# Eight-core attention + FFN layer: constant rows written by memsets, all early loads on one queue, and part of the strip copies issued by ScalarE

## The chip, the cores and the metric

One Trainium2 chip, all 8 cores, one program per core, no communication between them. The metric is the device time of the slowest core in microseconds (us). A launch counts as one measurement.

## The reference, cut to what matters

```
x = x + layernorm(attention(layernorm(x)))      # x: 4 x 1024 x 256
x = x + layernorm(ffn(layernorm(x)))
attention: c_q = x W_DQ^T; q = c_q W_UQ^T; c_kv = x W_DKV^T (64 wide); k = c_kv W_UK^T; v = c_kv W_UV^T
           16 heads of 16; scores = q k^T / 4, causal; softmax; context; W_O and bias
ffn:       signed Hadamard transform; up and gate (256 -> 1024); silu(gate) * up; signs; Hadamard; down (1024 -> 256)
```

## The kernel before, in words

Two cores share one of the four batches: each takes half of the 1024 queries (512 rows, in 4 chunks of 128) and computes keys and values for all 1024 tokens (4 chunks `a` = 0 to 3 of 256 tokens). All weights and x are f32; the score products run in bf16 with q and k split in three parts, high, middle and low ("hi", "mid", "low").

The steps of one chunk are: `x load` (256 KB), `ln1 sums` (VectorE), `ln1 root` (GpSimd), `ln1 norm` (VectorE), `xt` (TensorE transposes, line 1233), `xt copy` (ScalarE), `ckv` (line 1243), `ckv copy`, `q` (1255), `k` (1271), `v` (1282). TensorE needs `id load` for `xt`, `wdkv` for `ckv`, the folded `wq` (line 1213, from `uq load`, 512 KB, then `wq copy`) for `q`, and `kv load` (256 KB, W_UK and W_UV) for `k` and `v`. Each q or k chunk is then split: `hi` (ScalarE, line 956), `mid` (VectorE, 1064 and 1066), `low` (GpSimd, 894). A part that is ready is copied by DMA into six strips of 16 partitions of `q_stack` or `k_stack`, so that one matmul over 96 partitions sums the six products of the parts: those are the `strips` steps, 3 DMAs for a high part, 2 for a middle one, 1 for a low one (line 820). They are all issued by SyncE (SP), which waits on `part_ready` before each.

For a chunk of queries, `sa` (lines 1302 to 1309) computes all scores once, and `row` (VectorE, line 1074) takes their row maxima; `join`, `mt`, `max hi`, `max rest`, `max cast` and `max low` turn the maxima into three bf16 rows per head, and `max load` (SP, line 827) puts them into partitions 96 to 98 of `q_stack`. `st` (line 1328) computes the scores again, transposed, over 99 partitions: partitions 96 to 98 of `k_stack` hold ones, so the product subtracts the maximum. `exp` (ScalarE, line 987), `pv` (1347), `wo` (1357) and the FFN (`x2t` 1363, `had` 1372, `gu` 1387, `dn` 1399) follow. Beside this, GpSimd mixes W_down for the Hadamard fold (`mix`, line 876, 12 steps, after `d load`, 1 MB), and TensorE folds it (`wd`, 1222).

The ones are a load: `ones load` on ScalarE's queue, one DMA for each of the three partitions (line 930), 32 KB each, from an input `ones`.

The order on every engine is fixed when the program is built. A list scheduler (`Plan`) holds a cost for each step (`took`, `transfer`), due times (`WINDOWS`, `MIX_FROM` and the other constants) and the order of the first loads (`EARLY`); each engine then executes its list in order, and waits on semaphores. `LATER` loads wait for the last x chunk by SP's own wait (`x_waited`, line 784). `WARM_UP` puts matmuls on a tile of zeros (line 1206) ahead of chosen TensorE steps: 41 in all. Before, the first loads stand on two queues: SP has x 0, x 1, mask, h, x 3, x 2, kv; ScalarE has id and wdkv, uq, ones.

```
if kind == "ones load":
    for r in range(KM - KS):
        act.dma_start(k_stack[KS + r:KS + r + 1], ones[r:r + 1], max_dma_last_dim=2048).then_inc(ones_loaded, 16)
```

Of the kernel before, what the change touches and what calls it, by code (L numbers as in the profile page):

```python
# [91 lines left out]
STAY = 976.9
SLACK = {"PE": 38.0, "ACT": 155.0, "DVE": 5.0, "Pool": 4.0, "SP": 2237611528000.0, "FFN": 1000000000.0}
# [6 lines left out]
WARM_UP = {("xt", 0): 18, ("xt", 1): 1, ("xt", 2): 7, ("ckv", 3): 1, ("k", 0, 0): 4, ("k", 1, 0): 3, ("q", 1, 0): 6, ("wq",): 1}  # L100
# [6 lines left out]
NOT_BEFORE = ("mix", "signs", "signed", "w load", "g load", "s load", "s spread", "o load", "xr load", "d load")  # L107

LATER = ("s load", "o load", "xr load", "w load", "g load", "d load")
# [118 lines left out]
def took(op):  # L228
# [23 lines left out]
    if kind in BY_QUERIES:  # L252
# [53 lines left out]
def follows(op):  # L306
# [42 lines left out]
    if kind in ("q", "ckv"):  # L349
        return [("xt copy", a)] + [("wq copy",) if kind == "q" else ("id load",)]  # L350
# [1130 lines left out]
```

## Time and profile before

| | us |
|---|---|
| median of 3 runs (164.67 to 168.18) | 164.92 |
| profiled execution | 164.63 |
| span of its slowest core (core 7), first to last instruction | 162.8 |
| TensorE / VectorE / ScalarE / GpSimd busy in that span | 148.3 / 103.6 / 70.7 / 46.4 |

The time of the profiled execution is 1.8 us above the span; this part is before the first and after the last instruction. TensorE's busy time counts the matmuls on zeros too.

### The profile page before, as it was taken

To read this page: it belongs to the slowest core of one execution; us is meant where nothing else is said; L and a number is where in the kernel's file an instruction comes from. 1 tells how busy PE (TensorE), PEld (TensorE's weight loads), DVE (VectorE), ACT (ScalarE), POOL (GpSimd) and SP (SyncE) were. 2 spreads that over 40 slices of the span, in tenths; PEclk is the share of its full clock that TensorE was granted. 3 is DMA by queue.
4 is the path that set the end of the run, shared out by engine and by line. 5 is a ranking of instruction groups with operands and counts; after the bars stand their busy time and mean duration, and the time that the engine had idled before them with its cause. 6 is when DMAs were issued, how large, how long until landed. Compare 5 with 4: busy or idle time off the path is not lost.

```text
span 162.8 us, 4632 instructions; the slowest of 8 cores (158.3 to 162.8 us)
## 1 busy us (share of the span) xinstructions
PE 148.3 (91%) x1869; PEld 117.5 (72%) x1869; DVE 103.6 (64%) x253; ACT 70.7 (43%) x178; POOL 46.4 (28%) x85
## 2 busy tenths in 40 slices
PE   7797998979989996999999998999999999999970
PEld 2244556765654785487798877999999999899960
DVE  0613848989989893898999996543602145653342
ACT  1113552342566775004374809639688702202200
POOL 1410799999244950002200000002300002320021
PEclk9999999999999997899999999999999999999998
DMA  3960995645246999300000000000000000001000
GB/s 111 238 176 23 253 242 127 178 117 160 60 56 144 261 320 235 69 4 0 5 0 4 4 0 4 2 6 2 4 4 4 0 4 0 0 32 38 2 32 32
DMA packets 12868, 12.02 MB, mean 74 GB/s; under 512 B 1675, under 2 KB 12075, under 8 KB 12843
## 3 DMA queue, kind: packets, MB, share of 16 engines
q1 hardware_dynamic: 12024, 10.96, 26.6%
q10 hardware_dynamic: 822, 0.75, 1.9%
q8 instruction: 15, 0.25, 0.6%
q14 instruction: 7, 0.06, 0.2%
HBM read 6.16 MB, written 0.52 MB: 41 GB/s over the span
## 4 chain that ended last, share of the span: by engine, by line
PE 69%; POOL 10%; DMA 7%; DVE 4%; issue 3%; ACT 3%; SPq 1%; POOLq 0%; DVEq 0%; ACTq 0%
PE psum_X L1387 18%; PE psum_X L1347 11%; PE psum_X L1328 9%; PE psum_X L1302 9%; PE psum_X L1399 9%; DMA xk<-x_keys 7%; POOL hT L876 3%; PE psum_X L1372 2%; POOL late L876 2%; PE psum_X L1222 2%; PE psum_X L1357 2%; PE psum_X L1332 2%; POOL k_parts L894 2%; ACT probs L987 1%; PE psum_X L1309 1%
## 5 line engine op out<-in xcount | busy, mean ns | idle before, releaser
L1074 DVE TENSOR_REDUCE row_max<-psum_X 128x1 f32<-128x512 f32 (+3 forms) x76 | 44.7, 651 | 1.1 <-PE psum_X L1302 0.6
L987 ACT ACTIVATE probs<-psum_X 128x512 f32<-128x512 f32 x80 | 38.2, 564 | 15.6 <-PE psum_X L1328 14.0
L1387 PE MATMUL psum_X<-hx,wug 128*128 128x128 f32 x256 | 33.3, 279 | 0.0
L1387 PEld LDWEIGHTS psum_X<-hx,wug 128*128 128x128 f32 x256 | 30.5, 192 | 1.3 <-issue 1.0
L1328 PE MATMUL psum_X<-q_stack,k_stack 99*128 99x128 bf16 (+1 forms) x320 | 24.3, 215 | 1.7 <-issue 1.6
L1328 PEld LDWEIGHTS psum_X<-q_stack,k_stack 99*128 99x128 bf16 x320 | 20.5, 98 | 4.8 <-issue 2.8
L1302 PE MATMUL psum_X<-k_stack,q_stack 96*64 96x512 bf16 (+1 forms) x160 | 20.7, 346 | 0.9 <-DMA k_stack<-k_parts 0.9
L844 POOL TENSOR_SCALAR var_eps_lna<-mv_lna 128x1 f32<-128x1 f32 x4 | 0.9, 220 | 67.7 <-DVE mv_lna L1033 67.6
L1347 PE MATMUL psum_X<-probs,v_ones 128*32 128x128 f32 (+1 forms) x640 | 18.8, 270 | 0.0
L1347 PEld LDWEIGHTS psum_X<-probs,v_ones 128*32 128x32 f32 x640 | 16.8, 113 | 2.4 <-issue 1.2
L1014 ACT ACTIVATE tanh_g<-psum_X,ffn_constants 128x128 f32<-128x128 f32 x32 | 9.1, 369 | 16.4 <-PE psum_X L1387 16.4
L1399 PE MATMUL psum_X<-wd,hT 128*128 128x256 f32 x64 | 14.7, 380 | 0.0
L1302 PEld LDWEIGHTS psum_X<-k_stack,q_stack 96*64 96x64 bf16 x160 | 8.7, 111 | 6.3 <-issue 2.7
L1160 DVE SCALAR_TENSOR_TENSOR tanh_g<-tanh_g,psum_X 128x512 f32<-128x512 f32 x8 | 5.5, 682 | 12.2 <-ACT tanh_g L1014 12.2
L1206 PE MATMUL psum_X<-zeros 128*128 128x512 bf16 x41 | 11.9, 431 | 1.2 <-DVE zeros L1021 1.2
L1399 PEld LDWEIGHTS psum_X<-wd,hT 128*128 128x128 f32 x64 | 11.8, 190 | 1.4
L1103 DVE STREAM_TRANSPOSE xk<-psum_X 128x128 f32<-128x128 f32 x16 | 4.9, 309 | 12.0 <-PE psum_X L1347 11.9
L1309 PE MATMUL psum_X<-masks,ident 128*64 128x128 bf16 (+2 forms) x88 | 11.1, 244 | 0.0
L1030 DVE BATCH_NORM_STATS2 stats_ln<-xk 128x6 f32<-128x256 f32 x8 | 2.9, 410 | 9.5 <-DMA xk<-x_keys 9.5
L1206 PEld LDWEIGHTS psum_X<-zeros 128*128 128x128 bf16 x41 | 4.2, 109 | 6.5 <-issue 2.7
L1332 PE MATMUL psum_X<-masks,ident 128*128 128x256 bf16 x32 | 8.6, 283 | 0.0
L885 POOL TENSOR_TENSOR wd<-wd,scale_dp 128x256 f32<-128x256 f32 x8 | 5.5, 727 | 2.8 <-ACT wd L947 2.8
(95 smaller groups left out, 191.2 us busy)
## 6 DMA issues: line engine op xcount, KB each, us to landing
k_stack<-k_parts SPq DMA_DIRECT2D x24, 128.0 KB, 3.8
q_stack<-q_parts SPq DMA_DIRECT2D x24, 64.0 KB, 3.9
xk<-x_keys SPq DMA_DIRECT2D x4, 256.0 KB, 8.4
wd<-w_down_t SPq DMA_DIRECT2D x1, 1024.0 KB, 6.9
wug<-w_up_t SPq DMA_DIRECT2D x1, 1024.0 KB, 8.7
wug<-w_gate_t SPq DMA_DIRECT2D x1, 1024.0 KB, 12.4
probs<-w_q ACTq DMA_DIRECT2D x1, 512.0 KB, 7.2
xr<-x_own SPq DMA_DIRECT2D x1, 512.0 KB, 4.9
```

The lines of the kernel that those rows point to most:

```text
L876: nc.gpsimd.tensor_tensor(z_[:, :, sign], a_[:, :, 0], a_[:, :, 1], (ALU.add, ALU.subtract)[sign])\
L987: nc.scalar.activation(probs[:, slot, h:h + heads, first:WIDTH], scores, ACT.Exp, scale=DH ** -0.5)\
L1014: last = nc.scalar.activation(tanh_g[:, n % 2, cols], psum[bank][:, cols], ACT.Tanh, scale=scales_ug[:, JT + jt:JT + jt + 1])
L1074: nc.vector.tensor_reduce(of[:, columns], src[:, 0:pairs * keys].rearrange("p (i n) -> p i n", i=pairs), AX_X, ALU.max).then_inc(psum_take ...
L1206: nc.tensor.matmul(dst[:], zeros[:, 0:P], zeros[:], start=True, stop=True)
L1302: last = nc.tensor.matmul(to[:, 0:CK * whole].rearrange("p (a n) -> p a n", a=whole), queries, k_stack[0:KS, a:a + whole, at], start=(i == ...
L1309: last = nc.tensor.matmul(diagonal, ident16[:, G * h:G * (h + 1)], mask.unsqueeze(1).broadcast_to((P, pairs, P)), start=False, stop=True, ...
L1328: last = nc.tensor.matmul(dst[:, width * i:width * (i + 1)], k_stack[0:KM, kt // TK, at, P * (kt % TK):P * (kt % TK + 1)], q_stack[0:KM, q ...
L1332: last = nc.tensor.matmul(diagonal, ident16[:], mask_t.unsqueeze(1).broadcast_to((P, heads, G)), start=False, stop=True, skip_group_check= ...
L1347: last = nc.tensor.matmul(psum[bank][32 * h:32 * (h + 1), first:WIDTH], v_ones[:, kt, col:col + 32], probs[:, slot, h, first:WIDTH], start ...
L1387: last = nc.tensor.matmul(psum[bank][:, WIDTH * jj:WIDTH * (jj + 1)], wug[:, c, j0:j0 + P], hx[:, qt, c], start=(c == 0), stop=(c == DT - 1))
L1399: last = nc.tensor.matmul(psum[bank][:, 0:D], hT[:, qt % HIDDEN_SLOTS, jt], wd[:, jt, :], start=(jt == 0), stop=(jt == JT - 1))
```

## The change

1. The ones of chunks 0 and 1 are written by a memset each, at the head of the program: chunk 0 by VectorE right after the zeros, chunk 1 by GpSimd after its other memsets (it then waits for its own result). Each covers 3 partitions of 16 x 256 bf16 elements. The ones of chunks 2 and 3 come in one DMA (3 partitions x 16 KB) on SP, after `o load`. `st` waits for the source that its chunk of queries needs first.
2. All first loads stand on SP, in the order x 0, id, wdkv, uq, x 1, x 2, x 3, h, mask, k weights, v weights; id and wdkv are two steps, and so are the k and the v weights, with a semaphore each. ScalarE issues no load.
3. The strips of the high parts of chunks 0 and 1, q and k, are issued by ScalarE: 2 x 2 steps of 3 DMAs. SP keeps all others.
4. The scheduler's constants are others: due times, the place of the GpSimd mixes and of the later loads, slacks, transfer costs; `WARM_UP` has 25 matmuls where it had 41 (11 of them, not 18, ahead of the first transpose).

```
-WARM_UP = {("xt", 0): 18, ("xt", 1): 1, ("xt", 2): 7, ("ckv", 3): 1, ("k", 0, 0): 4, ("k", 1, 0): 3, ("q", 1, 0): 6, ("wq",): 1}
+WARM_UP = {("xt", 0): 11, ("xt", 2): 6, ("xt", 3): 2, ("k", 0, 0): 4, ("v", 1, 0): 2}
-EARLY = [("x load", 0), ("x load", 1), ("mask load",), ("h load",), ("id load",), ("uq load",), ("x load", 3), ("ones load",), ("x load", 2), ("kv load",)]
+EARLY = [("x load", 0), ("id load",), ("wdkv load",), ("uq load",), ("x load", 1), ("x load", 2), ("x load", 3), ("h load",), ("mask load",), ("kv load",), ("uv load",)]
-MIX_FROM, MIX_STEP, LATER_FROM, D_FROM = -439.2, -31.8, 30.4, -98.5
+MIX_FROM, MIX_STEP, LATER_FROM, D_FROM = -54.5, -401.6, 17.6, -168.9
+def engine_of(op):
+    return "ACT" if op[0] == "strips" and (op[3] == 0 and op[2] < 2) else ENGINE[op[0]]
...
+        def send_strips(queue, which, a, part):
+            queue.wait_ge(part_ready[part], turn[("hi", "mid", "low")[part], WHICH[which], a, (0, DT - 1)[which]] + 1)
+            stack, parts, loaded = ((q_stack, q_parts, q_loaded), (k_stack, k_parts, k_loaded))[which]
+            for strip in range(NS)[PART_STRIPS[which][part]]:
+                rows = stack[strip:KS:NS, a].rearrange("d (hh dt) n -> d hh (dt n)", dt=DT)
+                queue.dma_start(rows, parts[:, a, part]).then_inc(loaded[a], 16)
...
+                if kind == "ones load":
+                    sp.dma_start(k_stack[KS:KM, 2:NH], ones[:, 2:NH]).then_inc(ones_loaded, 16)
...
+            pool.wait_ge(pads_ready, 1)
+            nc.gpsimd.memset(k_stack[KS:KM, 1], 1.0).then_inc(ones_ready[1], 1)
+            pool.wait_ge(ones_ready[1], 1)
...
-                if kind == "ones load":
-                    for r in range(KM - KS):
-                        act.dma_start(k_stack[KS + r:KS + r + 1], ones[r:r + 1], max_dma_last_dim=2048).then_inc(ones_loaded, 16)
...
+                if kind == "strips":
+                    send_strips(act, *rest_)
...
             nc.vector.memset(zeros[:], 0.0).then_inc(zeros_ready, 1)
+            nc.vector.memset(k_stack[KS:KM, 0], 1.0).then_inc(ones_ready[0], 1)
...
-                        if qt == 0:
-                            pe.wait_ge(ones_loaded, 16 * (KM - KS))
+                        if qt < 2:
+                            pe.wait_ge(ones_ready[qt], 1)
+                        if qt == 2:
+                            pe.wait_ge(ones_loaded, 16)
```

## Rows read from the trace of the kernel before

**Rows 1.** Spans of the cores; us from the first to the last instruction
```profile
core 1: 158.3 us, clock 0.997
...
core 7: 162.8 us, clock 0.986
```

**Rows 2.** Windows of core 7, busy us and instructions of each engine, clock, DMA
```profile
0.00:20.00 20.00, 16.17 (x79) 7.98 (x80) 7.98 (x28) 5.33 (x11) 5.71 (x18) 1.00 0.58 157
20.00:40.00 20.00, 17.99 (x199) 12.76 (x198) 16.58 (x34) 7.39 (x23) 19.61 (x24) 1.00 0.68 167
40.00:60.00 20.00, 19.13 (x296) 13.22 (x295) 18.45 (x50) 12.98 (x32) 11.36 (x19) 1.00 0.65 159
```

**Rows 3.** Windows, line 1206 alone (matmuls on zeros): PE busy, PEld busy, clock, DMA
```profile
0.00:20.00 20.00, 8.06 (x27) 2.96 (x28) 1.00 0.58 157
20.00:40.00 20.00, 3.87 (x16) 1.25 (x14) 1.00 0.68 167
```

**Rows 4.** The chain that ended last, then the timeline: start us, us, what
```profile
2.73 12.16 DMA xk<-x_keys
...
14.91 0.75 DVE L1030 BATCH_NORM_STATS2 stats_ln<-xk 128x6 f32<-128x256 f32 x2 [5.46 <-DMA xk<-x_keys]
...
16.35 1.05 PE L1271 MATMUL psum_X<-ckvT,first_weights 64*128 64x128 f32 x8 [1.07 <-DMA first_weights<-w_first]
```

**Rows 5.** The page's DMA queues and issues: packets, MB, share of 16 engines
```profile
DMA packets 12868, 12.02 MB, mean 74 GB/s; under 512 B 1675, under 2 KB 12075, under 8 KB 12843
...
q8 instruction: 15, 0.25, 0.6%
q14 instruction: 7, 0.06, 0.2%
...
k_stack<-ones ACTq DMA_DIRECT2D x3, 32.0 KB
```

**Rows 6.** Windows; the last two columns are DMA share and GB/s
```profile
2.00:10.00 8.00, 6.73 (x25) 3.02 (x24) 3.36 (x12) 1.88 (x2) 2.24 (x5) 1.00 0.85 230
12.00:14.00 2.00, 1.90 (x16) 1.16 (x15) 0.00 (x0) 0.88 (x2) 0.00 (x0) 1.00 0.03 7
```

**Rows 7.** Timeline of SP's queue and of the steps that wait for it
```profile
15.32 4.02 SPq L820 DMA_DIRECT2D q_stack<-q_parts  x6
...
19.38 4.00 SPq L820 DMA_DIRECT2D k_stack<-k_parts  x6
...
26.62 0.41 PE L1305 MATMUL psum_X<-k_stack,q_stack 96*64 96x128 bf16 x8 [0.50 <-DMA k_stack<-k_parts]
...
35.57 0.77 DVE L1098 TENSOR_TENSOR max_parts<-max_rest,max_parts 16x128 bf16<-16x128 f32 x1
...
39.54 1.63 SPq L827 DMA_DIRECT2D q_stack<-max_parts  x2
...
42.73 0.40 PE L1328 MATMUL psum_X<-q_stack,k_stack 99*128 99x128 bf16 x4
```

**Rows 8.** Timeline of the head: memsets, and the first steps behind them
```profile
0.72 0.10 POOL L837 MEMSET minus_half<- 128x8 f32 x1 [0.29 <-POOLq L1473]
...
0.76 0.20 POOL L838 MEMSET v_ones<- 128x128 f32 x1
0.85 0.27 DVE L1021 MEMSET zeros<- 128x256 uint32 x1 [0.85 <-PEq L1473]
0.90 0.31 POOL L839 MEMSET v_ones<- 128x128 f32 x1
...
5.16 0.75 DVE L1030 BATCH_NORM_STATS2 stats_ln<-xk 128x6 f32<-128x256 f32 x2 [4.04 <-DMA xk<-x_keys]
...
6.29 0.24 POOL L844 TENSOR_SCALAR var_eps_ln<-mv_ln 128x2 f32<-128x2 f32 x1 [5.07 <-DVE mv_ln L1033]
```

**Rows 9.** Timeline and window of a stall of TensorE and the clock behind it
```profile
62.33 0.76 PE L1328 MATMUL psum_X<-q_stack,k_stack 99*128 99x128 bf16 x9 [1.62 <-issue]
```
```profile
62.00:66.00 4.00, 3.67 (x51) 2.77 (x52) 0.94 (x3) 2.24 (x5) 0.00 (x0) 0.59 1.16 221
```

More of the change, by code:

```diff
@@ L349, in follows @@
     if kind in ("q", "ckv"):
-        return [("xt copy", a)] + [("wq copy",) if kind == "q" else ("id load",)]
+        return [("xt copy", a)] + [("wq copy",) if kind == "q" else ("wdkv load",)]
     if kind == "ckv copy":
@@ L353, in follows @@
     if kind in ("k", "v"):
-        return [("ckv copy", a), ("kv load",)]
+        return [("ckv copy", a), ("kv load",) if kind == "k" else ("uv load",)]
     if kind == "v copy":
@@ L367, in follows @@
     if kind == "st":
-        return [("max load", a), ("ones load",)]
+        return [("max load", a)] + [("ones load",)] * (a > 1)
     if kind == "exp":
@@ L489, in gather @@
         self.due.update({op: -1e6 + 1000.0 * i for i, op in enumerate(EARLY)})
-        later = [("s load",), ("s spread",), ("o load",), ("xr load",), ("w load",), ("g load",)]
+        later = [("s load",), ("s spread",), ("o load",), ("ones load",), ("xr load",), ("w load",), ("g load",)]
         self.due.update({op: 1e3 * (LATER_FROM + LATER_STEP * i) for i, op in enumerate(later)})
@@ L565, in run @@
             done = end + TAIL[engine]
-            if engine == "SP" or op[0] in ("uq load", "id load", "ones load"):
-                later = took(op) - 500 if op[0] in ("strips", "max load", "s load", "s spread", "ones load") else 0
+            if engine == "SP" or op[0] == "strips":
+                later = took(op) - 500 if op[0] in ("strips", "max load", "s load", "s spread") else 0
                 queue = max(max(start + WAY[0], queue) + transfer(op), start + later + WAY[0] + 400)
@@ L711, in layer @@
         ones_loaded = sem("ones_loaded")
+        ones_ready = [sem(f"ones_ready_{a}") for a in range(2)]
         h_loaded = sem("h_loaded")
@@ L813, in _ @@
                 if kind == "strips":
-                    which, a, part = rest_
-                    sp.wait_ge(part_ready[part], turn[("hi", "mid", "low")[part], WHICH[which], a, (0, DT - 1)[which]] + 1)
-                    stack, parts, loaded = ((q_stack, q_parts, q_loaded), (k_stack, k_parts, k_loaded))[which]
-                    for strip in range(NS)[PART_STRIPS[which][part]]:
-                        rows = stack[strip:KS:NS, a].rearrange("d (hh dt) n -> d hh (dt n)", dt=DT)
-                        sp.dma_start(rows, parts[:, a, part]).then_inc(loaded[a], 16)
+                    send_strips(sp, *rest_)
                 if kind == "max load":
```

64 lines of the change are left out of this document (34 added, 30 removed).

## The prediction

> **What bounds the kernel now.** I read the spans of the cores first: 158.3 to 162.8 us [rows 1] for the same program, so a few us are the luck of one core. Then the windows, then the chain from its start. From 40 us on TensorE is busy for 19 us of 20 [rows 2], and the chain that ended last runs on it nearly all the way to 158 us; VectorE stands at 18.5 of 20 beside it. A time saved there needs less work, and the change removes none. The first 40 us are different. TensorE is busy for 16.2 + 18.0 us [rows 2], but 8.1 + 3.9 us of that are matmuls on zeros [rows 3]. So 5.8 us idle and 11.9 us filler, 17.8 us in all, do no work. What ends the waits there is a load: a chunk of x issued at 2.73 us lands 12.16 us later, and VectorE starts on it at 14.91 us after 5.46 us of nothing; the first `k` waits for its weights until 16.35 us [rows 4].
>
> Why does a load take 12 us? From 2 to 10 us the queues carry 230 GB/s, but from 12 to 14 us the 16 DMA engines are busy for 3%, while x is still outstanding [rows 6]. A share near 1/16 means one engine is working and the rest is done. The page has 12868 packets, 12843 under 8 KB: 25 are larger. The two instruction queues account for 15 of 16 KB and 7 of 8 KB; the remaining 3 must be the ones, 32 KB each in a single packet [rows 5]. The 15 packets of the q8 queue took 0.6% of 16 x 162.8 us, 15.6 us, thus 1.04 us per 16 KB. By size a 32 KB packet is about 2.1 us (estimate), and three of them 6.2 us. If they sit on one DMA engine, every load that has a share on it ends some 6 us late. That fits the idle machine at 12 to 14 us.
>
> The second narrow place is SP. From 15.32 us it issues 12 strips in 8.0 us (0.67 us each) for the first chunk, and `sa` starts at 26.62 us on the last k strip. Later the maxima are ready at 36.3 us (35.57 + 0.77), yet `max load` is issued at 39.54 us, behind other strips, and the first `st` starts at 42.73 us [rows 7].
>
> **The change part by part.** *The ones load goes.* Chunks 2 and 3 of x become loads six and seven. Sizes up to chunk 2: 256 + 64 + 64 + 512 + 256 + 256 = 1408 KB; at 230 GB/s [rows 6] 6.1 us from 2.0 us on, plus about 1 us to finish: 9.1 us; chunk 3 at 10.2 us. Before, the first of these two came at 14.91 us [rows 4]: 4.7 to 5.8 us earlier. The k weights are load ten, 1917 KB: 8.3 us, so 11.3 us instead of 16.35 [rows 4]: 5.0 us earlier. Chunk 1 comes later than before (about 7.8 us against 6), but it isn't wanted on TensorE before the work of chunk 0 is through. `uq` comes earlier, about 6.9 us.
>
> *One queue.* Eleven issues at 0.45 to 0.5 us each end near 6 us, ahead of the bytes (8.3 us of transfer), so the queue doesn't bind. x 0 no longer shares the engines with id and uq.
>
> *Memsets.* VectorE: 256 elements in 0.27 us [rows 8], thus 1.06 ns each. The new one has 4096 bf16 elements: 2.2 us if written as 2048 words like the zeros, 4.35 us if not. It begins at 1.1 us and ends at 3.3 or 5.5 us; the first `ln1 sums` began at 5.16 us [rows 8]. Cost 0 to 0.3 us; I take 0.3. GpSimd: 8 elements 0.10 us, 128 in 0.20 or, strided, 0.31 us [rows 8]: 0.83 to 1.75 ns each, so 1.8 us (as words) to 7.3 us, ending between 3 and 8.5 us. Its first root was at 6.29 us [rows 8]: cost 0 to 2.2 us for chunk 0. The bf16 rows are contiguous, the nearer row is the 0.83 one: 3.5 us, ending at 4.7, cost 0. The Trainium skill (VectorE: DVE Perf Modes, "Zero memsets can be issued as uint32 (trn2)") says a memset takes a cycle per element whatever the type and that a memset of zero may be issued as 4-byte words; here the value is 1.0, and by that rule the long form, 4.3 us, is what VectorE will show.
>
> *The remaining ones load*, 3 rows of 16 KB, costs about 1 us on each engine it uses, 3 us if all on one (from the 1.04 us of rows 5). It is issued behind `o load`, and `st` of chunk 2 needs it long after. It can hold a strip for 1 to 3 us; I take 0, with 1 us in the range.
>
> *Strips on ScalarE.* SP loses 12 issues, 8.0 us at 0.67 us. For chunk 0 it issues 6 rather than 12, so the last k strip goes out up to 4 us earlier relative to its parts. ScalarE pays the 8.0 us. It is busy for 5.3 + 7.4 of the first 40 us [rows 2], so 27 us are free; but the queue is in order, and behind each group of 3 issues (2 us) stand `hi`, `xt copy`, `ckv copy` and `v copy`, which TensorE waits for. Cost 0 to 8 us, I take 0.2: the issues fall where ScalarE would otherwise wait for TensorE. The Trainium skill (DMA: Bandwidth & Descriptors, "Issuing engines are not separate DMA queues") says that a second issuing engine saves only the sequencer's issue time. Here the issue time is just what is short: the rows show 0.67 us per issue and a maximum that waited 3.2 us for its turn [rows 7]. Were the strips' transfer the limit, this edit would give 0.
>
> *Less filler, new order.* 16 matmuls on zeros fewer, 12 us / 41 = 0.29 us each, 4.7 us less. They fill waits; removed alone they give nothing. They show how much of the early stretch is meant to close.
>
> **The sum.** x chunks 2 and 3: 4.7 to 5.8 us earlier. k weights: 5.0. First `sa`: k of chunk 0 at 11.3, its parts by 15, the strips out by 16, landed by 20 us (3 to 4 us as before, with W_down's megabyte beside them): 20 instead of 26.6 us. All inputs of the first dense stretch move by 5 us or more, and there are 17.8 us of non-work to shrink. The shift is the least of them, 5.0 us, less 0.3 and 0.2: **4.5 us**. What is late next is VectorE's row maxima. Profiled: 164.6 - 4.5 = 160.1; as a median 164.9 - 4.5 = **160.4 us**. Bounds: the most is 8 us (sa 6.6 us earlier, and a stall of TensorE of 1.62 us with the low clock behind it [rows 9] that falls away), 156.8; the least is 0.
>
> **The rivals.**
> (1) *The gain is given back later.* VectorE is busy 18.5 of 20 us at 40 to 60 us [rows 2], and the mixes on GpSimd fill 20 to 40 us with 19.6 us. If these two set the start of the dense stretch, an earlier x only lengthens waits behind them. For it: the chain passes through the mixes. Against: in 0 to 20 us VectorE is busy for 8.0 us only [rows 2], for want of x, and work moved into that stretch leaves the full one. Gain about 1.5 us: 163.4.
> (2) *Slower by ScalarE's queue.* Place: between `hi` and the next `xt copy` or `ckv copy` of chunks 0 and 1. Price: 12 issues, 8.0 us, all exposed. It cancels the gain above 4.5 us of exposure; in full 164.9 - 5.0 + 0.3 + 8.0 = 168.2. Against it: 27 free us. Less filler also makes the clock fall more easily: behind a stall of 1.62 us, TensorE had 0.59 of its clock from 62 to 66 us, that is 1.2 instead of 2.4 GHz for most of it [rows 9], 0.41 x 4 = 1.6 us of work lost. One such fall belongs to every case as noise.
> (3) *The ones are not the cause.* If 8 cores sharing the memory made x late, it lands near 14 us still, and only SP's relief stays, about 1 us: 163.9. The 3% at 12 to 14 us speaks against it.
> (4) *The memset on GpSimd is the long one* (7.3 us): root, norm, `xt`, `k` of chunk 0 some 2 us later: 162.5.
>
> **How the numbers follow.** The forecast, with its lesser form down to 3.3 us of gain, has 0.58; rival 1 0.22, rival 2 0.11, rival 3 0.04, rival 4 0.05. The measurement tells 2%, 3.3 us, from nothing. Faster by over 2% (under 161.6): 0.58 and a little of rival 4, 0.6. Within 2%: rivals 1, 3 and 4, and half-exposed forms of 2, 0.3. Slower: 0.1. The range reaches from the largest gain, 156.8, to rival 1 and the weak form of rival 2: 165.0.
>
> **What would show it.** In the trace after: the third chunk's sums near 9 to 10 us instead of 14.9; no wait of `k` for weights at 16 us; DMA share high until 10 us and no stretch at 3% with x outstanding; the first `sa` near 20 us, the first `st` before 36 us; VectorE's memset at 4.3 us. The prediction is wrong if x lands early and the dense stretch still begins as late, if TensorE waits for ScalarE's copies between strips, or if the idle time turns up after 40 us.

## The result and the profile after

The change gave 166.0 us (median of 10 runs, 165.2 to 166.6) against 164.8 us (10 runs). The ratio is 1.0065, 95% interval 1.0033 to 1.0097: a real loss of 0.3 to 1.0%, within the 2% of "same". The forecast was 160.4 us, with a range from 156.8 to 165.0. The prediction was wrong, in size and in sign: the measured median lies outside that range.

The profiled execution of the changed kernel took 166.17 us. Spans of the cores:

```profile
core 0: 158.8 us, clock 0.975
...
core 6: 164.2 us, clock 0.969
```

The median span is 161.7 us; before it was 160.8. I read core 6, and compare medians of all cores where one core could mislead. The windows answer to [rows 2]; under them is the line of the zeros alone, to [rows 3], and the windows of [rows 6]:

```profile
0.00:20.00 20.00, 14.54 (x70) 8.60 (x71) 12.96 (x32) 4.29 (x8) 10.95 (x25) 0.83 0.64 180
20.00:40.00 20.00, 18.02 (x197) 11.71 (x197) 15.78 (x30) 8.40 (x27) 19.44 (x19) 1.00 0.58 141
40.00:60.00 20.00, 18.58 (x286) 12.24 (x287) 18.73 (x47) 11.96 (x29) 7.34 (x14) 1.00 0.61 147
60.00:80.00 20.00, 18.20 (x197) 12.87 (x196) 15.10 (x38) 6.48 (x18) 3.82 (x8) 0.91 0.38 94
```
```profile
0.00:20.00 20.00, 4.96 (x15) 1.73 (x15) 0.83 0.64 180
20.00:40.00 20.00, 2.67 (x10) 0.83 (x10) 1.00 0.58 141
```
```profile
2.00:10.00 8.00, 4.41 (x15) 2.30 (x14) 6.25 (x12) 0.19 (x2) 3.99 (x4) 0.84 0.84 228
12.00:14.00 2.00, 2.00 (x11) 1.08 (x10) 0.78 (x4) 0.60 (x1) 1.04 (x3) 0.50 0.87 225
```

The empty stretch of the transfers at 12 to 14 us is gone (share 0.87, was 0.03). The granted clock is new here: 0.50 from 12 to 14 us, that is 1.2 instead of 2.4 GHz, and as low from 8 us on; before it was 1.00 in both windows. From 5.1 to 8.7 us TensorE had done nothing. The timelines of VectorE and GpSimd at the head, to [rows 4, 8]:

```profile
2.03 3.47 DVE L1037 MEMSET k_stack<- 3x4096 bf16 x1 [0.91 <-issue]
5.53 0.75 DVE L1046 BATCH_NORM_STATS2 stats_ln<-xk 128x6 f32<-128x256 f32 x2
...
9.88 0.75 DVE L1046 BATCH_NORM_STATS2 stats_ln<-xk 128x6 f32<-128x256 f32 x2
```
```profile
1.28 3.51 POOL L861 MEMSET k_stack<- 3x4096 bf16 x1
```

The third chunk's sums begin at 9.88 us, where they began at 14.91. And still TensorE does the first `k` as late as before:

```profile
2.43 2.68 PE L1222 MATMUL psum_X<-zeros 128*128 128x512 bf16 x8
8.70 1.09 PE L1249 MATMUL psum_X<-first_weights,xk 128*128 128x128 f32 x4 [3.59 <-DVE xk L1073]
9.58 3.63 PE L1229 MATMUL psum_X<-probs 128*128 128x256 f32 x8
...
16.16 1.08 PE L1287 MATMUL psum_X<-ckvT,first_weights 64*128 64x128 f32 x8
...
23.01 1.47 PE L1222 MATMUL psum_X<-zeros 128*128 128x512 bf16 x6
24.31 0.60 PE L1249 MATMUL psum_X<-first_weights,xk 128*128 128x128 f32 x4
24.84 0.41 PE L1321 MATMUL psum_X<-k_stack,q_stack 96*64 96x128 bf16 x8
```

`k` no longer waits for weights, but it stands at 16.16 us (16.35 before), the end of a serial chain: first sums, norm, `xt`, `wq` (3.6 us), `ckv`, `q`, four zeros. TensorE waited 3.59 us for the normalised first chunk, and `xt` then took 1.09 us, at half the clock. The first `sa` comes 1.8 us earlier, not 6.6, and on this core it waits for no strip: TensorE comes to it straight from six matmuls on zeros and the third chunk's `xt`. So it is on 6 of the 8 cores; before, 7 of 8 waited there for the last k strip, for up to 1.6 us. Of SP and the steps behind it, to [rows 7]:

```profile
38.85 1.64 SPq L846 DMA_DIRECT2D q_stack<-max_parts  x2
...
42.27 0.38 PE L1346 MATMUL psum_X<-q_stack,k_stack 99*128 99x128 bf16 x4 [0.23 <-issue]
```

The first `st` is 0.46 us earlier. Then comes the stall that answers to [rows 9], between the pv matmuls, with both loads of FFN weights ahead of it:

```profile
63.77 0.96 PE L1365 MATMUL psum_X<-probs,v_ones 128*32 128x128 f32 x27 [1.80 <-issue]
```
```profile
51.85 0.44 SPq L823 DMA_DIRECT2D wug<-w_up_t  x1
52.33 0.46 SPq L825 DMA_DIRECT2D wug<-w_gate_t  x1
```

The table has, from the profiled run of each kernel, the median over its 8 cores of the start of a step, and the number of cores on which TensorE stood for 0.7 us or more, for nothing that the trace names, between the scores of chunk 1 and the first gate and up matmuls ("stalled"). Ratios are to the kernel before, on the same chip. (The 0.7 is a bound that I chose; core 2 of after and core 4 of a_g_late, with 0.69 us each, fall just under it. The profiles of b_memset, b_memset_late, a_memset_late and a_wg_early are of disturbed runs; no conclusion rests on a difference under 1 us in them.)

| kernel | first k | first sa | st of chunk 1 | gate/up | span | stalled | ratio [95%] |
|---|---|---|---|---|---|---|---|
| before | 16.2 | 27.0 | 53.6 | 70.4 | 160.8 | 4 | 1 |
| after | 16.2 | 25.1 | 52.9 | 71.4 | 161.7 | 6 | 1.0065 [1.0033, 1.0097] |
| b_memset | 15.6 | 26.9 | 55.2 | 71.4 | 161.7 | 3 | 0.9993 [0.9958, 1.0028] |
| b_memset_late | 15.8 | 27.0 | 54.2 | 71.0 | 161.5 | 3 | 1.0048 [0.9993, 1.0103] |
| b_strips_act | 16.2 | 29.0 | 55.4 | 71.8 | 162.2 | 1 | 1.0094 [1.0066, 1.0122] |
| b_all | 18.5 | 32.1 | 58.4 | 74.7 | 165.0 | 0 | 1.0251 [1.0219, 1.0284] |
| a_strips_sp | 15.9 | 26.0 | 53.9 | 73.4 | 163.7 | 8 | 1.0170 [1.0135, 1.0204] |
| a_memset_late | 15.8 | 27.0 | 55.1 | 73.8 | 164.2 | 7 | 1.0140 [1.0094, 1.0186] |
| a_fill18 | 15.6 | 25.1 | 52.9 | 73.0 | 163.3 | 8 | 1.0050 [1.0007, 1.0094] |
| a_late_fill | 16.1 | 27.6 | 55.6 | 74.2 | 164.4 | 8 | 1.0192 [1.0143, 1.0242] |
| a_words | 14.9 | 23.5 | 51.2 | 70.0 | 160.3 | 5 | 1.0040 [1.0012, 1.0068] |
| a_c1_sp | 15.9 | 24.6 | 51.9 | 71.9 | 162.2 | 8 | 1.0069 [1.0035, 1.0103] |
| a_k_first | 11.6 | 26.8 | 56.9 | 75.3 | 165.6 | 8 | 1.0316 [1.0270, 1.0361] |
| a_combo | 9.7 | 25.2 | 54.6 | 72.1 | 162.4 | 4 | 1.0147 [1.0100, 1.0194] |
| a_g_late | 15.8 | 25.1 | 53.0 | 70.4 | 160.6 | 1 | 0.9921 [0.9882, 0.9960] |
| b_g_late | 16.3 | 27.4 | 53.8 | 70.4 | 160.7 | 2 | 0.9979 [0.9945, 1.0014] |
| a_wg_early | 16.3 | 25.6 | 58.5 | 76.3 | 166.6 | 0 | 1.0217 [1.0147, 1.0287] |
| a_words_g_late | 16.1 | 25.7 | 53.1 | 70.3 | 160.6 | 1 | 0.9924 [0.9893, 0.9954] |
| a_c1_g_late | 16.2 | 25.0 | 53.4 | 70.5 | 160.8 | 2 | 0.9927 [0.9874, 0.9980] |
| a_all_g_late | 15.8 | 25.1 | 52.6 | 69.7 | 159.9 | 0 | 0.9898 [0.9848, 0.9948] |

Behind the first gate and up matmuls every kernel takes 90.2 to 90.4 us to its end (medians); what differs in them happens before. Before against after: 1.9 us ahead at the first `sa`, 0.7 at the scores of chunk 1, 1.0 behind at gate/up.

### The profile page after: what moved, and what is told of

It is laid out like the page before. It is cut to its first block, busy times and chain, and to the rows that moved or that the text cites. A ratio compares the mean times of both kernels' runs of the same rounds, so it can differ in the third digit from the quotient of the medians.

```text
span 164.2 us, 4601 instructions; the slowest of 8 cores (158.8 to 164.2 us)
## 1 busy us (share of the span) xinstructions
PE 147.7 (90%) x1853; PEld 116.2 (71%) x1853; DVE 109.0 (66%) x254; ACT 69.9 (43%) x178; POOL 50.0 (30%) x86
## 4 chain that ended last, share of the span: by engine, by line
PE 59%; DVE 17%; issue 4%; ACTq 3%; ACT 1%; DVEq 1%; POOLq 0%; POOL 0%
PE psum_X L1405 17%; DVE row_max L1090 10%; PE psum_X L1365 10%; PE psum_X L1417 8%; PE psum_X L1346 8%; PE psum_X L1318 6%; ACTq L791 3%; PE psum_X L1390 2%; PE psum_X L1375 2%; PE psum_X L1350 1%; DVE k_parts L1082 1%; DVE xk L1125 1%; DVE rest L1080 1%; PE psum_X L1325 1%; PE psum_X L1238 1%
## 5 line engine op out<-in xcount | busy, mean ns | idle before, releaser
L1405 PE MATMUL psum_X<-hx,wug 128*128 128x128 f32 x256 | 32.2, 278 | 0.0
L1346 PE MATMUL psum_X<-q_stack,k_stack 99*128 99x128 bf16 (+1 forms) x320 | 23.3, 214 | 0.4 <-issue 0.2
L1346 PEld LDWEIGHTS psum_X<-q_stack,k_stack 99*128 99x128 bf16 x320 | 20.0, 97 | 4.2 <-issue 2.3
L1318 PE MATMUL psum_X<-k_stack,q_stack 96*64 96x512 bf16 (+1 forms) x160 | 21.4, 350 | 0.7 <-DVE row_max L1090 0.5
L1365 PE MATMUL psum_X<-probs,v_ones 128*32 128x128 f32 (+1 forms) x640 | 19.7, 271 | 1.8 <-issue 1.8
L1365 PEld LDWEIGHTS psum_X<-probs,v_ones 128*32 128x32 f32 x640 | 16.9, 112 | 4.5 <-issue 3.1
L1318 PEld LDWEIGHTS psum_X<-k_stack,q_stack 96*64 96x64 bf16 x160 | 7.9, 110 | 9.4 <-issue 3.1
L1222 PE MATMUL psum_X<-zeros 128*128 128x512 bf16 x25 | 7.6, 446 | 1.2 <-DVE zeros L1036 1.2
L962 ACT ACTIVATE wd<-psum_X,ffn_constants 128x256 f32<-128x256 f32 x8 | 3.4, 470 | 10.2 <-PE psum_X L1238 10.2
L1189 DVE TENSOR_TENSOR hT<-tanh_g,psum_X 128x512 f32<-128x512 f32 x8 | 5.3, 683 | 3.3 <-PE psum_X L1405 1.8
## 6 DMA issues: line engine op xcount, KB each, us to landing
wug<-w_gate_t SPq DMA_DIRECT2D x1, 1024.0 KB, 12.5
```

The costliest lines, as they stand in the source:

```text
L1222: nc.tensor.matmul(dst[:], zeros[:, 0:P], zeros[:], start=True, stop=True)
L1318: last = nc.tensor.matmul(to[:, 0:CK * whole].rearrange("p (a n) -> p a n", a=whole), queries, k_stack[0:KS, a:a + whole, at], start=(i == ...
L1346: last = nc.tensor.matmul(dst[:, width * i:width * (i + 1)], k_stack[0:KM, kt // TK, at, P * (kt % TK):P * (kt % TK + 1)], q_stack[0:KM, q ...
L1365: last = nc.tensor.matmul(psum[bank][32 * h:32 * (h + 1), first:WIDTH], v_ones[:, kt, col:col + 32], probs[:, slot, h, first:WIDTH], start ...
L1405: last = nc.tensor.matmul(psum[bank][:, WIDTH * jj:WIDTH * (jj + 1)], wug[:, c, j0:j0 + P], hx[:, qt, c], start=(c == 0), stop=(c == DT - 1))
```

## The parts alone, in the order of before

**b_memset.** Only the ones: two memsets, and one late DMA for chunks 2 and 3.

```
+            nc.gpsimd.memset(k_stack[KS:KM, 1], 1.0).then_inc(ones_ready[1], 1)
+            nc.vector.memset(k_stack[KS:KM, 0], 1.0).then_inc(ones_ready[0], 1)
+                    sp.dma_start(k_stack[KS:KM, 2:NH], ones[:, 2:NH]).then_inc(ones_loaded, 16)
-                        act.dma_start(k_stack[KS + r:KS + r + 1], ones[r:r + 1], max_dma_last_dim=2048).then_inc(ones_loaded, 16)
```

> The kernel before, in its own order, with one part of the change: the ones of chunks 0 and 1 by memsets, those of chunks 2 and 3 in one late DMA on SP; the loads stay on two queues. Theory of the prediction (late x holds the whole kernel back): sums of the third chunk at 9 to 10 us instead of 14.9, and 3 to 5 us faster, 160 to 162 us. Theory of the order (TensorE works through chunks 0 and 1 until 24 us in a fixed order, and only the k weights at 16.35 us were late, by 1.1 us): sums of the third chunk just as early, first k at most 1.1 us earlier, total within 1 us of before.

Measured 0.9993. The timeline of VectorE on core 4, and the window where the transfers had been idle:

```profile
10.68 0.75 DVE L1035 BATCH_NORM_STATS2 stats_ln<-xk 128x6 f32<-128x256 f32 x2 [0.76 <-DMA xk<-x_keys]
```
```profile
12.00:14.00 2.00, 2.00 (x10) 0.79 (x11) 0.60 (x4) 0.26 (x1) 0.93 (x2) 1.00 1.00 237
```

So the cause named in [rows 4 to 6] was right. The trace of before has the three packets of 32 KB, on the queue of ScalarE's loads, 1.5 to 2.2 us each, between 7.9 and 13.4 us on core 4. Without them the next x comes at 10.7 us, not 14.9, and the transfers run on at 12 to 14 us. It was worth nothing, because TensorE's fixed order is at work on chunks 0 and 1 until 24 us.

**b_memset_late.** The same with VectorE's memset behind the third chunk's sums.

```
+                    if a == 2:
+                        nc.vector.memset(k_stack[KS:KM, 0], 1.0).then_inc(ones_ready[0], 1)
```

> The kernel before in its own order and with two load queues, ones by memsets as in b_memset, but VectorE's memset behind the third chunk's sums instead of at the head. b_memset had its first k 0.6 us earlier than before although its first sums came 0.6 us later. Theory of the first chain: first k at 15.0 us, total 0.3 to 1 us faster than before. Theory that SP's queue of strips is the bound from 15 to 27 us in this order: first k earlier, first sa still at 27 us, total the same.

1.0048, not told apart from no change. Moving the memset away from the head gains nothing here.

**b_strips_act.** Only the strips: the high parts of chunks 0 and 1 go out from ScalarE, right behind their `hi`.

```
+    for a in range(2):
+        for which in range(2):
+            op = ("strips", which, a, 0)
+            plan.program["SP"].remove(op)
+            last = ("hi", WHICH[which], a, (0, DT - 1)[which])
+            plan.program["ACT"].insert(plan.program["ACT"].index(last) + 1, op)
```

> The kernel before, in its own order, with one part of the change: the high strips of chunks 0 and 1 are issued by ScalarE, each step right behind the hi copy that it sends. Theory that SP's queue is a bound: first sa 2 to 4 us earlier than 27.0 us (median of the cores), total 1 to 2 us faster. Theory that ScalarE's queue pays it back: v copy and xt copy wait behind strips for 2 to 4 us, first sa less than 1.5 us earlier, total unchanged or up to 1 us slower.

0.9% slower, by the mechanism of rival 2. ScalarE on core 6:

```profile
19.34 1.91 ACTq L791 DMA_DIRECT2D k_stack<-k_parts  x3
21.30 0.60 ACT L963 ACTIVATE xT<-psum_X 128x512 f32<-128x512 f32 x1 [1.99 <-issue]
```

The copy of the second chunk's transposes stands behind three issues, and the first `sa` of all cores moves from 27.0 to 29.0 us.

**b_all.** The order of before, with its 41 zeros, and all structural parts: memsets, one load queue in the changed order, ScalarE's strips.

> The kernel before with all structural parts of the change (memsets, one load queue in the order of after, ScalarE's strips) but the order of steps of before on every engine, and its 41 matmuls on zeros. If the parts themselves are worth nothing or cost, it comes out near the kernel after, 165 to 166 us. If the parts are good and the new order is what costs, it comes out faster than before, 160 to 163 us.

2.5% slower. VectorE on core 6:

```profile
6.32 0.25 DVE L1049 BATCH_NORM_AGGREGATE mv_ln<-stats_ln 128x2 f32<-128x6 f32 x2
9.97 0.75 DVE L1046 BATCH_NORM_STATS2 stats_ln<-xk 128x6 f32<-128x256 f32 x2 [3.41 <-DMA xk<-x_keys]
10.76 0.25 DVE L1049 BATCH_NORM_AGGREGATE mv_ln<-stats_ln 128x2 f32<-128x6 f32 x2
10.93 0.70 DVE L1073 TENSOR_SCALAR xk<-xk,mv_ln,rstd_ln 128x256 f32<-128x256 f32 x2
```

The second chunk is now the fifth load. In the old order VectorE does its sums ahead of the norm of chunk 0, so chunk 0 waits for a load that it doesn't need. The new order (norm of chunk 0 first, 25 zeros) wins back 1.9 of these 2.5%: 1.0065. Which part of the order does it was not taken apart.

## The parts taken back, in the order of after

**a_strips_sp.** ScalarE's four groups return to SP.

```
+    for a in range(2):
+        for which in range(2):
+            op = ("strips", which, a, 0)
+            plan.program["ACT"].remove(op)
+            plan.program["SP"].insert(plan.program["SP"].index(("strips", which, a, 1)), op)
```

> The kernel after with its order, but the high strips of chunks 0 and 1 back on SP, each ahead of the strips of its middle part. If ScalarE's queue is what eats the gain (v copy waited 4.5 us behind strips in the trace after), it is 0.5 to 2 us faster than after, xt copy of the third chunk near 25 us instead of 27.4. If SP's queue is the tighter one, the first sa moves from 25.1 to 27 us or later and it is 0.5 to 2 us slower than after.

Slower by 1.0% than the changed kernel. In this order ScalarE's strips do help.

**a_c1_sp.** The same, for chunk 1 alone (`for a in (1,)`).

> The changed kernel with the six high strips of chunk 1 given back to SP, ahead of its middle strips; those of chunk 0 stay on ScalarE. Theory A (strips on ScalarE help where SP is behind, on chunk 0, and cost where ScalarE's next copy is wanted, on chunk 1): first sa stays at 25.1 us, v copy and the transposes' copy of the third chunk 1 to 2 us earlier, the total 0.5 to 1.5 us faster than the changed kernel, 164.5 to 165.5. Theory B (SP is the narrow place for both chunks): the scores of chunk 1 start later and the total is 0.5 to 1.5 us slower, as all four groups on SP gave 167.6, 1.7 us over the changed kernel's in the comparison with the kernel before. Theory C: neither, within 0.3 us.

1.0069, the changed kernel's. It begins chunk 1's scores 1.0 us earlier: in the changed kernel, v's copy on core 6 waits behind six issues, the last three of them 3.06 us:

```profile
22.66 1.27 ACTq L791 DMA_DIRECT2D q_stack<-q_parts  x2
23.96 3.06 ACTq L791 DMA_DIRECT2D k_stack<-k_parts  x3
27.12 0.38 ACT L980 ACTIVATE v_ones<-psum_X 128x256 f32<-128x256 f32 x1 [4.52 <-issue]
```

Yet it is 0.5 us later at gate/up, with all 8 cores stalled. That was the first sign that something behind 53 us eats the lead.

**a_memset_late, a_fill18, a_late_fill.** VectorE's memset behind the last sums; 18 zeros instead of 11 ahead of the first `xt`; both.

```
-            nc.vector.memset(k_stack[KS:KM, 0], 1.0).then_inc(ones_ready[0], 1)
+                    if a == 3:
+                        nc.vector.memset(k_stack[KS:KM, 0], 1.0).then_inc(ones_ready[0], 1)
```
```
+    WARM_UP.update({("xt", 0): 18})
```

> The kernel after, with VectorE's memset of ones moved from the head to behind the sums of the last chunk of x, where VectorE had 3 us of nothing. The first sums began at 5.5 us on every core after, right behind the memset, against a median of 4.9 us before. Theory of the first chain (x 0, norm, xt, wq, ckv, q, k set the pace until 24 us): sums at 3.5 to 4.5 us, first k 1 to 1.5 us earlier than 16.2, total 0.5 to 1.5 us faster than after. Theory that the stretch from 34 us on is set by VectorE's row maxima alone: nothing.

> The kernel after, with 18 instead of 11 matmuls on zeros ahead of the first transpose, as before; order unchanged. In the profiled run after, 7 of 8 cores show a granted clock of 0.5 for 3.4 to 6.8 us somewhere between 7 and 14 us, before only one core. Theory of the clock: that stretch goes away, xt and ckv take 0.63 and 0.66 us instead of 1.09 and 1.12, total 0.5 to 1 us faster than after. Theory that it hides behind waits: nothing.

> Both edits: VectorE's memset late and 18 matmuls on zeros. If the two costs are on one chain and add, 1 to 2.5 us faster than after, 163.5 to 165 us, level with or under before. If TensorE's matmuls on zeros now stand in the way of an earlier first transpose (18 end at 7.0 us), no more than the late memset alone.

The late memset costs 0.7% more than the changed kernel, and with 18 zeros as well 1.3%; both were expected to be faster than it. VectorE on core 6 then has it ahead of q's middle part, and the first `sa` is 1.9 us later:

```profile
16.04 3.47 DVE L1069 MEMSET k_stack<- 3x4096 bf16 x1 [0.91 <-issue]
19.54 0.42 DVE L1081 TENSOR_TENSOR rest<-psum_X,q_parts 128x256 f32<-128x256 f32 x1
```

With 18 zeros the first `xt` of core 2 is at full clock (0.63 us, not 1.09) and the first `k` of all cores 0.6 us earlier. The first `sa` is where it was (25.1 us), so TensorE did not keep that lead, and the ratio is not told apart from the changed kernel's. Later all 8 cores stall, for 1.4 to 3.0 us. Core 2, first TensorE's timeline, then a window:

```profile
8.70 0.63 PE L1250 MATMUL psum_X<-first_weights,xk 128*128 128x128 f32 x4 [1.25 <-DVE xk L1074]
...
63.29 0.27 PE L1351 MATMUL psum_X<-masks,ident 128*128 128x256 bf16 x1 [2.97 <-issue]
```
```profile
64.00:66.00 2.00, 2.00 (x33) 1.22 (x23) 0.79 (x4) 0.37 (x1) 0.00 (x0) 0.50 0.38 102
```

A stall of 2.97 us, and half the clock behind it: gate/up is 1.6 us later than in the changed kernel. Why the stalls are longest here is open.

**a_words.** Both memsets as 4-byte words, each with two bf16 ones (1.0019378662109375 as f32).

```
+            nc.vector.memset(k_stack[KS:KM, 0].rearrange("p h n -> p (h n)").bitcast(F32), TWO_ONES).then_inc(ones_ready[0], 1)
+            nc.gpsimd.memset(k_stack[KS:KM, 1].rearrange("p h n -> p (h n)").bitcast(F32), TWO_ONES).then_inc(ones_ready[1], 1)
```

> The changed kernel, with both memsets of ones written as 4-byte words that hold two bf16 ones each (half as many elements, the same bytes). In the changed kernel VectorE's memset takes 3.47 us and the sums of the first chunk begin behind it at 5.53 us, where they began at 4.2 to 5.4 us before. Theory A (the front of the chain, chunk 0's sums, norm, transposes and dense work, sets the pace, and the memset stands in front of it): the memset takes 1.75 us, the first sums begin near 4 us, TensorE's first transposes 1 us earlier if the weights are there, and the total is 0.5 to 1.2 us under the changed kernel's 166, that is 165 to 165.5. Theory B (the weights' loads end last at the first dense work, so the memset is covered): sums earlier, but the copy of the first wq at 9.6 us and the total within 0.3 us of the changed kernel. Theory C (the front of the chain does not matter at all): no change either; told apart from B by whether the wq copy moves.

VectorE, then GpSimd, of core 4:

```profile
1.60 1.76 DVE L1038 MEMSET k_stack<- 3x2048 f32 x1 [0.48 <-issue]
3.40 0.75 DVE L1047 BATCH_NORM_STATS2 stats_ln<-xk 128x6 f32<-128x256 f32 x2
```
```profile
1.27 1.80 POOL L862 MEMSET k_stack<- 3x2048 f32 x1
```

Half the time for the same bytes. The profiled run is ahead by 1.3 us at the first `k` and by 1.7 at chunk 1's scores; the ratio, 1.0040, is not told apart from 1.0065.

**a_k_first.** Chunk 0 in another order: k ahead of `wq` and q on all engines, k weights ahead of `uq load`. **a_combo** is this with a_words and a_c1_sp.

```
+    reorder("PE", [("xt", 0), ("ckv", 0), k0, k1, ("wq",), q])
...
+    reorder("SP", [("x load", 0), ("id load",), ("wdkv load",), ("kv load",), ("uq load",), ("x load", 1), ("x load", 2), ("uv load",), ("x load", 3), ("h load",), ("mask load",)])
+    WARM_UP.update({("k", 0, 0): 0, ("wq",): 2, ("q", 0, 0): 2})
```

> The changed kernel with the work of chunk 0 in another order: behind its ckv TensorE does k ahead of wq and q (wq and q then get the two zeros each that k had), VectorE, ScalarE and GpSimd take k's parts first and its strips go out first, and the k weights are loaded ahead of the large q weights. Theory A (the fixed order of chunk 0's work ahead of the first k, with wq and its 2 MB load in it, sets when the strips can leave, not the loads that came earlier in the changed kernel): k at 12 instead of 16.2 us, q at 16, the first sa at 21 to 23 us instead of 25.1, and the total 1 to 4 us faster than the changed kernel, 162 to 165. Theory B (what the start gains is swallowed by VectorE's full stretch from 30 to 60 us): sa 2 to 4 us earlier but the total within 0.5 us of 166. Theory C (the q strips or TensorE itself end last): sa within 1 us of 25.1, total unchanged.

> The three edits of this batch together: ones as words, chunk 1's high strips on SP, k ahead of q in chunk 0. Theory A (each is on the front chain and they add): 161.5 to 164.5 us, faster than the kernel before by 0.3 to 3 us. Theory B (one wait replaces another, VectorE's stretch from 30 to 60 us sets the end): within 0.7 us of the best of the three single ones. Theory C (the fixed order of the rest, drawn up for other times, turns an earlier start into idle time): first sa 2 us or more earlier, the dense stretch's start and the total within 0.5 us of the changed kernel.

Both slower, by 2.5% and 0.8% than the changed kernel. `k` is at 11.6 us, and the first `sa` at 26.8, later than in the changed kernel (the load ahead of `wq` is 512 KB, not the 2 MB of the expectation). TensorE on core 6:

```profile
11.51 1.69 PE L1309 MATMUL psum_X<-ckvT,first_weights 64*128 64x128 f32 x8 [0.38 <-ACT ckvT L996]
...
13.96 3.63 PE L1251 MATMUL psum_X<-probs 128*128 128x256 f32 x8
...
26.66 0.41 PE L1343 MATMUL psum_X<-k_stack,q_stack 96*64 96x128 bf16 x8 [0.16 <-DVE rest L1102]
```

`wq` was moved and not removed: q now follows it at 18.3 us (14.2 in the changed kernel), and the first `sa` still stands behind both and behind chunk 1's work. What it waits for last is VectorE's `rest` of chunk 1, not a load. In a_combo `k` is at 9.7 us, and the first `sa` again at 25.2: an early `k` alone does not bring `sa` forward.

## Where the time goes, and the stall near 61 us

TensorE's time up to the first gate and up matmul, in three stretches. All four have done the same matmuls by the end, and here the figures are means over the 8 cores, so that they add up. Each cell has idle time / matmuls on zeros / the rest, in us:

| | to the first `k` | from there to the scores of chunk 1 | from there to gate/up | all | sum |
|---|---|---|---|---|---|
| before | 2.6 / 7.8 / 5.6 | 3.4 / 4.7 / 29.3 | 1.1 / 0 / 16.0 | 7.2 / 12.5 / 50.9 | 70.6 |
| after | 4.7 / 5.3 / 6.3 | 3.5 / 2.6 / 30.2 | 1.1 / 0 / 17.3 | 9.3 / 8.0 / 53.8 | 71.1 |
| a_g_late | 4.3 / 5.5 / 6.2 | 3.8 / 2.6 / 30.6 | 0.2 / 0 / 16.9 | 8.3 / 8.1 / 53.8 | 70.2 |
| b_g_late | 3.1 / 7.6 / 5.7 | 3.5 / 4.6 / 29.6 | 0.7 / 0 / 15.9 | 7.3 / 12.2 / 51.2 | 70.7 |

Of the 4.5 us of zeros that the change saved, 2.2 became idle time, nearly all of it ahead of the first `k`. The rest, the same matmuls, grew by 2.9 us. The last stretch has 1.1 us more of W_down's fold, which before stood ahead of the scores of chunk 1. Its idle time, mostly the stall, is 1.1 us in both. So the stall is a loss that both kernels have. The profiles do not show it as what sets them apart.

The records of the instruction queue show a 16 KB packet near each stall:

```
kernel, core      packet        TensorE stands   resumes   after the landing
before, 7      59.91 to 60.82   60.71, 1.62 us    62.33         1.51
before, 6      59.42 to 60.38   60.53, 1.29 us    61.82         1.44
after, 6       61.45 to 62.37   61.97, 1.80 us    63.77         1.40
after, 4       60.47 to 61.39   61.22, 1.56 us    62.78         1.39
after, 5       60.25 to 61.50   61.71, 1.42 us    63.13         1.63
a_g_late, 4    59.43 to 60.67   61.31, 0.69 us    62.00         1.33
before, 0      58.86 to 59.92   (no stall)
a_g_late, 6    57.06 to 58.44   (no stall)
```

TensorE resumes 1.3 to 1.6 us after the packet has landed, on all 13 cores of these three kernels that stand for 0.6 us or more. How long it stands goes by where TensorE is when the packet lands. From a core's first scores of chunk 1 to the landing it is 6.8 us before and 7.9 in after (means). Before, the two cores with 6.3 us or less do not stand, two with 6.4 and 6.7 stand for 0.5 us, and the four with 7.0 to 7.9 for 1.1 to 1.8; in after it goes from 0.4 us on the core with 7.1 to 1.8 on the one with 8.95. Is the packet late because of the weights in flight?

**a_g_late, b_g_late.** The gate weights' load moves behind the q strips of the fourth chunk, in the order of after and of before.

```
+    sp_order.remove(("g load",))
+    sp_order.insert(sp_order.index(("strips", 0, 3, 2)) + 1, ("g load",))
```

> The changed kernel with one load moved on SP's queue: the second megabyte of FFN weights (gate) is issued behind the q strips of the fourth chunk, near 60 us, instead of at 52 us with the first. In the changed kernel TensorE stands still for 0.9 to 1.8 us near 61 us in the middle of a run of pv matmuls on 6 of 8 cores, for nothing that the trace names, about when a 16 KB packet of its instruction queue lands; the half clock follows the longer ones. Theory A (the packet of instructions is held up behind the 2.5 MB of weights that are in flight then, and this stall is where the lead at the scores of chunk 1 goes): the stall is under 0.7 us on most cores, the first gate and up matmuls come 1 to 2 us earlier after the same scores, the total 1 to 2 us faster than the changed kernel, 162.5 to 164. Theory B (the stall belongs to the instruction stream itself, with short pv matmuls read faster than they can be fetched, whatever the loads do): stall and total unchanged within 0.4 us. Theory C (the gate weights now land too late): a wait for weights at the first gate matmul, slower.

> The kernel before with the same move of the gate weights' load behind the q strips of the fourth chunk. Before, 4 of 8 cores show the stall, 1.1 to 1.8 us, in a run of scores near 61 us. Theory A (held up by the weights in flight): gone, 0.5 to 1.5 us faster than the kernel before, so the stall is common to both and only larger in the changed one. Theory B (instruction stream itself): unchanged within 0.4 us. Theory C: the weights come late, slower.

SP's timeline on core 6 of a_g_late, TensorE's, and a window of 4 us:

```profile
51.31 0.44 SPq L826 DMA_DIRECT2D wug<-w_up_t  x1
...
59.52 0.59 SPq L828 DMA_DIRECT2D wug<-w_gate_t  x1
```
```profile
60.45 0.98 PE L1368 MATMUL psum_X<-probs,v_ones 128*32 128x128 f32 x32
```
```profile
62.00:66.00 4.00, 4.00 (x48) 2.21 (x46) 3.79 (x11) 1.43 (x4) 0.72 (x2) 1.00 0.90 230
```

The run of 32 pv matmuls has no hole; from 62 to 66 us TensorE is busy for 4.00 us, where core 6 of after had 2.23. One core stalls instead of six. The packet lands 6.5 us behind the first scores of chunk 1, not 7.9, the idle time of the last stretch falls from 1.1 to 0.2 us, gate/up come 1.0 us earlier, and the ratio falls from 1.0065 to 0.9921: theory A, for the stall. In the order of before the same move gives 0.9979, not told apart from 1 and less than theory A allowed: the packet lands at 6.2, not 6.8 us, and 2 cores stall instead of 4.

With the move in both orders the changed kernel is thus the faster one, 0.9921 against 0.9979 (the intervals just overlap), where without it it is the slower one. The meeting of the gate weights with the instruction packet costs more in its order. Why is open: the two loads of weights go out at nearly the same time in both (gate at 51.7 us before, 51.9 after), and the idle time above is the same.

The Trainium skill (Runtime: NRT & Kernel Launch, "Instruction fetch mechanics") says that instructions are streamed in blocks of 16 KiB over a DMA queue of the sequencer's own, and that the cost of a block boundary is "mostly hidden". The 15 packets of q8 are of that size, and behind 64 us, where most of them land, TensorE in before, after and a_g_late never stands for 0.3 us or more without a named cause; near 61 us the boundary cost up to 1.8 us in the changed kernel and 2.97 in a_fill18.

**a_wg_early.** Up weights behind the first maxima's load, gate weights near 44 us.

```
+    for op, behind in ((("w load",), ("max load", 0)), (("g load",), ("strips", 1, 2, 2))):
+        sp_order.remove(op)
+        sp_order.insert(sp_order.index(behind) + 1, op)
```

> The changed kernel with both megabytes of FFN weights issued earlier, up behind the first maxima's load near 41 us and gate behind the last k strips of the third chunk near 44 us, instead of both at 52 us. The machine's transfers are at 0.33 of their share from 30 to 43 us and higher later. Theory A (the instruction packet near 60 us is held up by weights in flight): they have landed by 55 us, no stall near 61 us, total 1 to 2 us faster than the changed kernel, 162.5 to 164. Theory B (the instruction stream itself): stall and total unchanged. Theory C (strips and maxima of the second and third chunk now share the engines with the weights): the second chunk's scores 0.5 to 2 us later, and what the stall gives back is lost there.

2.2% slower: the stall at 61 us is gone, and a longer one stands ahead of the scores of chunk 1, on core 5:

```profile
57.71 1.44 PE L1350 MATMUL psum_X<-q_stack,k_stack 99*128 99x128 bf16 x12 [3.09 <-issue]
```

It is not an instruction packet: on this core the last one had landed at 50.99 us, 6.7 us before TensorE resumed, and the next came at 62.3. These scores wait for the maxima's load, issued at 49.05 us with both megabytes of weights ahead of it, which is the likely cause; its landing is not in the trace.

**a_words_g_late, a_c1_g_late, a_all_g_late.** The move with the edits of a_words; of a_c1_sp; of both and a_fill18.

> The changed kernel with the ones as 4-byte words and the gate weights' load behind the q strips. Theory A (the memset of 3.5 us on VectorE ahead of the first sums, and the stall near 61 us, are the two losses of the changed kernel): both gains add, 162 to 163.3, 1 to 2.5 us under the kernel before: the order of the changed kernel is then the better one, as its earlier scores say. Theory B (the lead is swallowed anyway, by VectorE's full stretch): within 0.5 us of the words alone, which was at 1.004 of the kernel before.

> The changed kernel with the gate weights' load behind the q strips (0.992 of the kernel before) and chunk 1's high strips back on SP. With the strips alone, the scores of chunk 1 began 1.0 us earlier than in the changed kernel and all 8 cores then stood for 1.0 to 2.1 us near 61 us; the total was the changed kernel's. Theory A (ScalarE's strips of chunk 1 cost a real 0.5 to 1 us on the front chain, hidden behind the stall so far): 162.8 to 163.5 where the kernel before has 165, 0.3 to 1 us faster than the gate load's move alone. Theory B (they cost nothing that reaches the end): the same 0.992 within 0.3 us.

> The same two edits, and the ones as 4-byte words, and 18 matmuls on zeros ahead of the first transposes instead of 11, so that TensorE keeps its full clock in the first dense work. Theory A (early clock, memset and ScalarE's strips each hold up the front, and nothing gives the lead back once the stall is gone): first sa at 22.5 to 24.5 us, total 161.5 to 163 where the kernel before has 165, ratio 0.98 to 0.988. Theory B (VectorE's full stretch from 30 to 60 us sets the end): first sa earlier, total within 0.4 us of the gate load's move alone, 0.990 to 0.994. Theory C (the weights needed by the first wq are not there yet, and the added filler and the earlier sums only wait): no change in the first sa either.

0.9924, 0.9927 and 0.9898: none is told apart from 0.9921. The three front edits together may be worth 0.2%, or nothing. a_all_g_late is the fastest kernel, 0.5 to 1.5% under before.

## Why the prediction was wrong

*What bounds the kernel.* The late loads and the packets behind them were read rightly: predicted 9 to 10 us for the third chunk, 9.88 measured. That they bounded anything was not. The 5.46 us were VectorE's wait, and TensorE did not need that chunk before 24 us. The 1.07 us of `k` were the only wait of TensorE for a load in [rows 4], so 1.07 us was the most that these loads could give there.

*The sum* is the step that failed: "The shift is the least of them, 5.0 us". A minimum over inputs that come earlier holds only if every input does, and "k of chunk 0 at 11.3" took the landing of its weights for its start. Chunk 0's chain did not move: its sums began at 5.53 instead of 5.16 us, and `k` stood at 16.2 us in both (medians), behind `xt`, `wq`, `ckv` and q in TensorE's list. The next link, "20 instead of 26.6 us" for the first `sa`, failed by itself too: with `k` at 9.7 us a_combo has it at 25.2. Of the 5.0 us, the first `sa` got 1.9 and chunk 1's scores 0.7, while 1.1 us of W_down's fold was put off behind them. Up to gate/up the 16 zeros less gave 4.5 us back; 2.2 went to idle time and 2.9 into the rest (means). So the step of the prediction is known, but why the kernel became slower by 0.65%, instead of staying as it was, is only partly shown. The half clock on 7 of 8 cores near 8 to 14 us is in that rest, but a_fill18, which takes most of it away, is not told apart from the changed kernel. The meeting of the gate weights with the instruction packet costs the changed kernel 1.4%, and the kernel before 0.2%, not told apart from nothing. That would be enough for the loss; how the order does it is open.

*Memsets.* I allowed 4.35 us or 2.2 on VectorE, and 3.5 on GpSimd; measured 3.47, 1.76 as words, and 3.51. The end at 5.5 us came out by luck: the memset was 0.9 us shorter than I took it for, and I had left out the 0.91 us ahead of it. The 0.3 us were too few for the front: `xt` begins at 8.70 us on all cores, with words at 6.6 to 7.2. On the whole kernel words made no difference that could be measured. The Trainium skill (VectorE: DVE Perf Modes, "Zero memsets can be issued as uint32 (trn2)") counts elements whatever their type, and the trace agrees: 0.85 ns for a bf16, 0.86 for a 4-byte word. By its rule a memset of zeros can be issued as words; here one of 1.0 was, and took half the time.

*Strips on ScalarE*, taken at 0.2 us. In the old order they cost 2.0 us at the first `sa` and 0.9%; in the new one they gain 1.0%. Rival 2 had the place right, and the 27 free us of ScalarE, an average, said nothing of it.

*Less filler.* I wrote that it makes the clock fall more easily and priced it as noise. It fell on 7 of 8 cores in the first 15 us, and `xt` took 1.09 us instead of 0.63.

*The rivals.* Rival 1 came nearest: the gain is given back later. But it named VectorE. The same VectorE work stands in a_g_late, with the stall nearly gone and 1.4% less time, so a full VectorE is not enough to explain this loss. And [rows 9] showed the stall. I used it for the price of the clock, and never asked what releases it, or what the loads of the weights meet there. Rivals 3 and 4 did not happen.

## What to carry to other kernels

Trace one chain from the first load to the step in question before you add up what comes earlier: the gain is the least shift along that chain, the unmoved link included. The engine's own list ahead of the step, filler too, is such a link. A stall that the profile puts down to nothing ("issue") should be set beside the packets of the instruction queue and the large loads in flight; moving one 1 MB load 7 us back took 1.4% off the changed kernel, and the change itself had cost 0.65%. A fixed order and its structural parts are priced together: the strips cost 0.9% in one order and gained 1.0% in the other.

## What the runs showed of the hardware

TensorE's wait for a 16 KB instruction packet ended 1.3 to 1.6 us after the landing. A row of 32 KB went as one packet of 1.2 to 2.2 us. Six issues of strips on ScalarE took 4.9 us on core 6, one group of three 3.06 us, where SP took 0.67 us each in [rows 7]. A memset of 3 x 4096 bf16 takes 3.47 us on VectorE and 3.51 on GpSimd, and half of that as words.
